# Edge weights stored scaled by their four angular factors; equivariant loop unrolled, its weight loads on SyncE, copies of rows and column numbers in PSUM

**Profile.** How to read it: one execution, slowest core, us unless ns; L and a number is a source line. 1 busy time by engine, 2 the same in 40 slices (tenths; PEclk the granted TensorE clock), 3 DMA queues, 4 the chain that set the end, 5 groups by cost and what they waited for, 6 DMA issues and landing times. The chain is left out here.

```text
span 8526.5 us, 87943 instructions
## 1 busy us (share of the span) xinstructions
PE 3078.5 (36%) x14090; PEld 2260.8 (27%) x14090; DVE 4154.4 (49%) x11814; ACT 1698.0 (20%) x5575; POOL 4826.6 (57%) x4952
## 2 busy tenths in 40 slices
PE   6988885666665400000000025555555410000000
PEld 5777774444444200000000012233333300000000
DVE  3333335545443425556567655555555613344466
ACT  0110002111110102222222115555555100000000
POOL 5666664666666355554544335555555167766655
PEclk7665567777777655555555567667677655555555
DMA  3333336655555121111111022222222122111211
GB/s 94 87 85 88 86 87 169 190 171 164 168 168 155 24 53 38 37 40 33 40 33 35 14 61 74 75 76 77 78 77 78 43 63 54 48 49 48 50 40 30
DMA packets 409459, 656.54 MB, mean 77 GB/s; under 512 B 144308, under 2 KB 244854, under 8 KB 408916
## 3 DMA queue, kind: packets, MB, share of 16 engines
q0 software_dynamic: 187184, 437.87, 19.1%
q10 hardware_dynamic: 127152, 159.46, 6.2%
q1 hardware_dynamic: 94836, 55.99, 2.5%
HBM read 555.91 MB, written 97.02 MB: 77 GB/s over the span
## 5 line engine op out<-in xcount | busy, mean ns | idle before, releaser
L1315 POOL DMA_INDIRECT mb_rows<-x_tab,mb_idx x906 | 856.9, 946 | 841.3 <-ACT mb_ps L1364 568.6
L1640 POOL DMA_INDIRECT eq_frow<-f_tab,srcS x880 | 858.1, 975 | 754.3 <-DVE eq_msg L1779 434.3
L810 POOL DMA_INDIRECT s_rows<-y_split,srcS x880 | 869.2, 988 | 542.9 <-issue 226.7
L496 POOL DMA_INDIRECT s_rows<-in_x,srcS x880 | 861.9, 979 | 464.6 <-issue 255.1
L1958 POOL DMA_INDIRECT gt_rows<-h_tab,gt_idx x906 | 878.6, 970 | 430.5 <-issue 286.2
L1702 PE MATMUL eq_ps<-eq_msg,eq_onehot 128*128 128x320 f32 x1760 | 838.7, 644 | 708.5 <-DVE eq_onehot L202 641.3
L1662 ACT ACTIVATE eq_pb<-eq_wrow 128x64 f32<-128x64 f32 (+1 forms) x3520 | 894.4, 335 | 751.0 <-issue 434.3
L1690 PE MATMUL eq_ps<-ident,eq_x 128*128 128x128 f32 x49 | 13.9, 287 | 2072.2 <-DMA eq_m<-in_L_gnn_W_l_D 2072.2
L1702 PEld LDWEIGHTS eq_ps<-eq_msg,eq_onehot 128*128 128x128 f32 x1760 | 472.9, 282 | 1074.2 <-DVE eq_acc L1787 780.8
L990 DVE TENSOR_TENSOR s_agg<-s_agg,s_ps 128x256 f32 x880 | 369.7, 420 | 698.4 <-DMA s_es<-in_side 363.0
L883 PE MATMUL s_ps<-s_onehot,s_rows 128*128 128x128 bf16 x5280 | 525.5, 262 | 474.6 <-issue 281.4
(11 more groups left out here) (432 smaller groups left out, 6187.7 us busy)
## 6 DMA issues: line engine op xcount, KB each, us to landing
eq_wrow<-w_tab ACTq DMA_DIRECT2D x223, 264.0 KB
w_tab<-s_wrow ACTq DMA_DIRECT2D x220, 264.0 KB
s_es<-in_side ACTq DMA_DIRECT2D x220, 136.0 KB
mb_rows<-x_tab,mb_idx POOLq DMA_INDIRECT x906
gt_rows<-h_tab,gt_idx POOLq DMA_INDIRECT x906
s_rows<-in_x,srcS POOLq DMA_INDIRECT x880
s_rows<-y_split,srcS POOLq DMA_INDIRECT x880
eq_frow<-f_tab,srcS POOLq DMA_INDIRECT x880
```

What stands on the lines that cost most here:

```text
L496: pool.indirect_dma_start(rows[:, n % SLOTS, :], None, a["x"], bass.IndirectOffsetOnAxis(ap=s["srcS"][:, n:n + 1], axis=0)).then_inc(gathe ...
L810: pool.indirect_dma_start(rows[:, n % SLOTS, :], None, t["ys"], bass.IndirectOffsetOnAxis(ap=s["srcS"][:, n:n + 1], axis=0)).then_inc(gath ...
L1315: pool.indirect_dma_start(rows[:, r, n, :], None, t["x1"], bass.IndirectOffsetOnAxis(ap=idx[:, r, n:n + 1], axis=0)).then_inc(gathered[r][ ...
L1640: pool.indirect_dma_start(frow[:, n % SLOTS, :], None, t["f"], bass.IndirectOffsetOnAxis(ap=s["srcS"][:, n:n + 1], axis=0)).then_inc(gathe ...
```

**Starting point.**

| what | value |
|---|---|
| median of 3 runs | 8512.21 us |
| the profiled execution: its own time | 8528.38 us |
| its span | 8526.5 us |
| busy PE / DVE / ACT / POOL | 3078.5 / 4154.4 / 1698.0 / 4826.6 us |
| mean DMA share at 1500 to 1700 us (second SAGE loop) | 0.63, 190 GB/s |
| mean DMA share at 5300 to 5900 us (equivariant loop) | 0.27, 76 GB/s |

**Task.**

```python
h = SILU_NORM * jax.nn.silu(edge_scalars @ (W_fc1 / 8.0))
weight = h @ (W_fc2 / 8.0)
f0, f1 = fctp_scalar(x0, x1, node_attr, W_l1_0, W_l1_1, MUL)
g0, g1 = f0[edge_src], f1[edge_src]
e0, e1 = edge_attr[:, :1], edge_attr[:, 1:]
outA = wA * g0 * e0
outB = wB * jnp.einsum('euk,ek->eu', g1, e1) / SQRT3
outC = (wC * g0)[..., None] * e1[:, None, :]
outD = wD[..., None] * g1 * e0[..., None]
mA, mB, mC, mD = (seg(outA) * inv, seg(outB) * inv, seg(outC) * inv, seg(outD) * inv)   # segment sums by dst
```

**Modification.** The two SAGE loops now scale the weights when they evict them: 16 instructions of ScalarE in a body instead of one, 256 numbers stored per edge instead of 132, `wrow` with 2 buffers instead of 4, and VectorE's copy of the factors is gone. Their sums rotate over 3 PSUM banks instead of 4; a fourth holds the column numbers that the one-hots are compared with. VectorE's loop of the first SAGE is unrolled.

In `equivariant` SyncE loads each weight tile by a DMA of its own. ScalarE copies the gathered rows of a quad into PSUM, and that copy frees GpSimd's slots. VectorE multiplies loaded weights by the copied rows. The sums rotate over 4 banks instead of 8. All loops are unrolled.

```diff
-WW = D + 4
+WW = 2 * D
+WBUFS = 2

+def scaled_weights(act, wrow, ps, es, w_ready):
+    for n in range(WB):
+        for f in range(4):
+            lo = n * P + (64 if f else 0)
+            last = act.activation(wrow[:, n, 64 * f:64 * f + 64], ps[:, lo:lo + 64], ACT.Copy,
+                                  scale=es[:, 2 * P + 4 * n + f:2 * P + 4 * n + f + 1])
+    last.then_inc(w_ready, 1)
...
 # sage_first, ScalarE (the same in sage_second)
-                if k >= BUFS:
-                    act.wait_ge(w_out[h], 16 * (k // BUFS))
-                act.activation(wrow[:, h, :, 0:D], ps[:, 7, :].rearrange("p (n d) -> p n d", n=WB), ACT.Copy,
-                               scale=SILU_NORM / 8).then_inc(w_ready, 1)
+                if k >= WBUFS:
+                    act.wait_ge(w_out[k % WBUFS], 16 * (k // WBUFS))
+                scaled_weights(act, wrow[:, k % WBUFS], ps[:, 7], es[:, h], w_ready)
...
-                act.wait_ge(e4_ready, k + 1)
...
 # sage_first, TensorE (the same rotation in sage_second)
-                    pe.wait_ge(added, n + 1)
-                    pe.matmul(ps[:, u % 4, P:P + 1], onehot[:, u], s["ones"][:, 0:1], start=True, stop=True)
-                    pe.matmul(ps[:, u % 4, 0:P], rows[:, slot], onehot[:, u], start=True, stop=True).then_inc(step_done, 1)
+                    pe.wait_ge(added, n + 2)
+                    pe.matmul(ps[:, n % 3, P:P + 1], onehot[:, u], s["ones"][:, 0:1], start=True, stop=True)
+                    pe.matmul(ps[:, n % 3, 0:P], rows[:, slot], onehot[:, u], start=True, stop=True).then_inc(step_done, 1)
...
 # both SAGE loops and equivariant, VectorE
+            dve.tensor_copy(iota, s["iota"][:]).then_inc(iota_in, 1)
+            dve.wait_ge(iota_in, 1)
...
-def load_weights(eng, t, wrow, q, r, first):
-    e = eng.snap(4 * q - first).with_bounds(min_val=0, max_val=WTILES - 4)
-    return eng.dma_start(wrow[:, r].rearrange("p n f -> p (n f)"), t["w"][:, bass.ds(e * WW, 4 * WW)])
+def load_weights(eng, s, t, wrow, q, w_row_in):
+    tiles = node_tiles(eng, s, q)
+    for u in range(4):
+        e = eng.snap(4 * q + u - tiles[u]).with_bounds(min_val=0, max_val=WTILES - 1)
+        eng.dma_start(wrow[:, q % 4, u], t["w"][:, bass.ds(e * WW, WW)]).then_inc(w_row_in[q % 4], 16)
...
 # equivariant, SyncE
+            for q in range(QUADS):
+                if q >= 4:
+                    sp.wait_ge(msg_ready, q - 1)
+                load_weights(sp, s, t, wrow, q, w_row_in)
...
 # equivariant, GpSimd
-                    pool.wait_ge(msg_ready, q - 3 + 2)
+                    pool.wait_ge(fr_ready, q - 3)
...
 # equivariant, ScalarE
-            with act.Fori(0, QUADS // 4) as i:
-                for r in range(4):
-                    tiles = node_tiles(act, s, 4 * i + r)
-                    act.wait_ge(msg_ready, 4 * i + r + 1)
-                    act.wait_ge(w_row_in[r], 16 * i + 16)
-                    for u in range(4):
-                        at = act.snap(u + tiles[0] - tiles[u]).with_bounds(min_val=0, max_val=u) if u else 0
-                        for f in range(4):
-                            lo = 0 if f == 0 else 64
-                            last = act.activation(pb[:, r % 2, u, f].rearrange("p c w -> p (c w)"),
-                                                  wrow[:, r, bass.ds(at, 1), lo:lo + 64].rearrange("p o f -> p (o f)"),
-                                                  ACT.Copy, scale=wrow[:, r, bass.ds(at, 1), D + f])
-                    last.then_inc(pb_ready, 1)
...
+            for q in range(QUADS):
+                r, i = q % 4, q // 4
+                for u in range(4):
+                    act.wait_ge(gathered[4 * r + u], 16 * i + 16)
+                if q >= 2:
+                    act.wait_ge(msg_ready, q + 1)
+                act.copy(ps[:, 4 + q % 2], frow[:, 4 * r:4 * r + 4].rearrange("p u d -> p (u d)")).then_inc(fr_ready, 1)
...
 # equivariant, TensorE
+            for q in range(QUADS):
+                r = q % 2
+                pe.wait_ge(onehot_ready, q + 1)
+                pe.wait_ge(msg_ready, q + 3)
+                for u in range(4):
+                    pe.wait_ge(added, 4 * q + u + 5)
+                    pe.matmul(ps[:, u, 0:MC], onehot[:, 4 * r + u], msg[:, r, u], start=True, stop=True).then_inc(step_done, 1)
...
 # equivariant, VectorE: message
                 if part == 0:
                     dve.wait_ge(step_done, 4 * q + 4)
-                    dve.wait_ge(pb_ready, q + 5)
-                    for u in range(4):
-                        dve.wait_ge(gathered[4 * r + u], 16 * i + 16)
+                    dve.wait_ge(fr_ready, q + 1)
+                    dve.wait_ge(w_row_in[r], 64 * i + 64)
...
+                p4, mm = wrow[:, r].rearrange("p u (k c w) -> p u k c w", k=4, c=2), msg[:, q % 2]
+                f4 = ps[:, 4 + q % 2].rearrange(by, u=4, w=32)
```

More of the change, by code:

```diff
@@ L166, in build @@
     return nc
[L169 to L186, removed]
 def broadcast(ap, shape, axis):
@@ L193, in node_tiles, with one_hot @@
 def node_tiles(eng, s, i4):
-    word = eng.value_load(s["stepT"][0:1, bass.ds(i4, 1)], min_val=0, max_val=(1 << 24) - 1)
+    word = eng.value_load(s["stepT"][0:1, i4:i4 + 1], min_val=0, max_val=(1 << 24) - 1)
     return [eng.snap((word >> (6 * n)) & 63).with_bounds(min_val=0, max_val=TILES - 1) for n in range(4)]
-def one_hot(dve, s, onehot, b, half):
+def one_hot(dve, s, onehot, b, half, iota):
     four = [P, 4, P]
-    return dve.tensor_tensor(onehot[:, 4 * half:4 * half + 4], broadcast(s["iota"][:], four, 1),
-                             broadcast(s["dstS"][:, bass.ds(4 * b, 4)], four, 2), ALU.is_equal)
+    return dve.tensor_tensor(onehot[:, 4 * half:4 * half + 4], broadcast(iota, four, 1),
+                             broadcast(s["dstS"][:, 4 * b:4 * b + 4], four, 2), ALU.is_equal)
 def setup(nc, a, t, s):
@@ L439, in sage_first @@
         ea_in = [sem(f"ea_in{b}_") for b in range(BUFS)]
-        w_out = [sem(f"w_out{b}_") for b in range(BUFS)]
+        w_out = [sem(f"w_out{b}_") for b in range(WBUFS)]
         erow_out = [sem(f"erow_out{b}_") for b in range(BUFS)]
-        e4_ready = sem("e4_ready")
         h_psum, h_ready, w_psum, w_ready = sem("h_psum"), sem("h_ready"), sem("w_psum"), sem("w_ready")
@@ L488, in _ @@
                 sp.wait_ge(es_in[b], 16 * len(range(b, BODIES + AHEAD, BUFS)))
-                sp.wait_ge(w_out[b], 16 * len(range(b, BODIES, BUFS)))
+            for b in range(WBUFS):
+                sp.wait_ge(w_out[b], 16 * len(range(b, BODIES, WBUFS)))
         @block.gpsimd
@@ L619, in one_hots, with add @@
                 dve.wait_ge(step_done, 4 * b + 4 + CREDIT - U)
[L620 to L624, removed]
+                one_hot(dve, s, onehot, b, half, iota).then_inc(onehot_ready, 1)
+            def add(n, tile):
+                dve.wait_ge(step_done, n + 1 + CREDIT)
+                dve.wait_ge(added, n + 4)
                 into = agg[:, bass.ds(tile, 1), :].rearrange("p o n -> p (o n)")
-                dve.tensor_tensor(into, into, ps[:, u % 4, 0:P + 1], ALU.add).then_inc(added, 1)
-            def body(k, i, h, whole):
-                later = not isinstance(i, int) or i > 0
+                dve.tensor_tensor(into, into, ps[:, n % 3, 0:P + 1], ALU.add).then_inc(added, 1)
+            for k in range(BODIES):
+                h, i = k % BUFS, k // BUFS
                 for u in range(U):
@@ L882, in steps @@
                             at = part * HID + f * P
-                            last = pe.matmul(ps[:, u % 4, half(f)], rows[:, slot, at:at + P], onehot[:, u],
+                            last = pe.matmul(ps[:, n % 3, half(f)], rows[:, slot, at:at + P], onehot[:, u],
                                              start=(part == 0), stop=(part == 2))
@@ L1738, in _ @@
             dve.wait_ge(w_in, 16 * 22)
-            do(dve.tensor_scalar(fscale[:], attr[:], 1.0 / 32.0 ** 0.5, None, ALU.mult))
+            do.put(dve.tensor_scalar(fscale[:], attr[:], 1.0 / 32.0 ** 0.5, None, ALU.mult))
+            do(dve.tensor_scalar(wscale[:], attr[:], SILU_NORM / 8 / 32.0 ** 0.5, None, ALU.mult))
             do(dve.tensor_scalar(m2[:, 0], m2[:, 0], rowscale[:], None, ALU.mult))
@@ L1782, in add @@
-            def add(q, r, u, tile):
-                n = 4 * q + u
+                    dve.tensor_tensor(to(slice(P, P + 96)), p4[:, :, 1:4, 0], f4[:, :, 0].unsqueeze(2).broadcast_to(wide), ALU.mult)
+                else:
+                    dve.tensor_tensor(to(slice(P + 96, MC)), p4[:, :, 0, 0].unsqueeze(2).broadcast_to(wide), f4[:, :, 1:4],
+                                      ALU.mult).then_inc(msg_ready, 1)
+            def add(n, tile):
                 dve.wait_ge(step_done, n + 1 + 8)
@@ L1786, in add @@
                 into = acc[:, bass.ds(tile, 1), :].rearrange("p o c -> p (o c)")
-                dve.tensor_tensor(into, into, ps[:, 4 * (r % 2) + u, 0:MC], ALU.add).then_inc(added, 1)
-            def turn(i, r, ahead):
-                q = 4 * i + r
```

(26 more changed lines are left out.)

94 lines of the change are left out of this document (29 added, 65 removed).

**Predicted.** The prediction took a cycle through ScalarE to bound the equivariant loop, with GpSimd binding after the change. Its sum was 8512 - 350 (equivariant loop) + 40 (SAGE loops) = 8202, say 8200 us, range 8090 to 8350 us.

**After the run.** New time over old: 1.021, so slower.

| what | before | changed |
|---|---|---|
| median, 8 runs each, same chip | 8515.05 us | 8695.41 us (8680.83 to 8705.21) |
| ratio | | 1.021, 95% interval 1.0197 to 1.0222 |
| the profiled execution: its own time, its span | 8528.38, 8526.5 us | 8700.28, 8698.5 us |
| busy PE / DVE / ACT / POOL | 3078.5 / 4154.4 / 1698.0 / 4826.6 us | 3098.3 / 4113.9 / 1538.9 / 4730.4 us |
| moved by DMA | 656.54 MB | 769.02 MB |

The account below looks back on a forecast made before the run.

Parts of the forecast that it names:

- ScalarE's 4.1 us of scaling a quad bound the loop: Equivariant loop: a cycle through ScalarE sets 6.95 us a quad; the change removes the scaling, leaving one copy of about 0.6 us.
- VectorE has 4.7 us of work a quad: Equivariant loop: VectorE keeps at most 4 x 0.482 + 4 x 0.694 = 4.7 us a quad.
- GpSimd then binds: Equivariant loop after the change: 1.24 us a gather, 4.95 us a quad against 6.95, saving 440 us over 880 gathers.
- The term of -350 us: Equivariant loop: net saving forecast, 440 us from GpSimd's pace less 90 us taken off.
- 90 us off for four banks, VectorE's slack and bigger traffic: Equivariant loop: deduction from the 440 us for little VectorE slack, half as many banks for sums, and larger weight loads.
- should stay off the path: SAGE loops: 3.5 us more ScalarE work in a body of 11.8 us, with ScalarE mostly idle, was to cost no time.
- three banks and 55 MB of stores together +40 us: Both SAGE loops: three banks instead of four and 55 MB more stores, estimated to cost 40 us together.
- The strongest slower case: SAGE loops: 3.5 us of scaling on every body's path, 220 x 3.5 = 770 us, about 8930 us; chance of slower 0.05.

**Why the prediction was wrong.**

The prediction was 8200 us (8090 to 8350) and 0.92 for faster; the kernel took 8695.41 us, ratio 1.021 to the kernel before. The main cause: in the changed kernel GpSimd's gathers come in long back-to-back runs, 10.5 on average against 4.5 before, and late in such a run many register instructions of SyncE and VectorE take 0.7 us instead of 0.04 us. The weight loads, four a quad with computed addresses, came late, and most of the expected gain of the loop was lost to that. With a pause of 1.43 us ahead of each quad's gathers added, and nothing taken away, no run was longer than four gathers and the ratio fell from 1.0323 to 1.0026 on one chip (chips differ: the changed kernel stands at 1.021 on the one of the result and at 1.032 on this one). Which part of the change made the runs long, the scaling gone or the slots freed earlier by the copy, was not isolated.

Step by step:

- **ScalarE's 4.1 us of scaling a quad bound the loop, and the change removes it: the removal held, the bound was only part of the story.** One copy of 589 ns a quad is left, and ScalarE is busy 49.5 of 600 us instead of 347.3. But the scaling filled 4.1 of a quad's 6.95 us; ScalarE's register instructions over 0.4 us took another 328 us over the loop, 1.5 us a quad by their sum. The same slowing was thus in the trace of before, on the engine that issued the loads there.
- **VectorE has 4.7 us of work a quad: held.** Its adds and widest messages kept their durations (480 and 685 ns; 482 and 694 before).
- **"GpSimd then binds", at 1.24 us a gather, 4.95 us a quad: this step failed.** The gather takes 0.94 us plus a gap of 0.30 us as read, but the loop ran at 1.79 us a gather. The term of -350 us came out as +38 us (1522.9 to 1560.8 us), 388 of the 495 us by which the forecast missed. The sum had no line for SyncE's issuing. Undisturbed it would not have needed one: a quad of loads takes 3.8 us, under 4.95. In a run of gathers the median distance of two loads is 3.6 us at 5 to 8 us of the run's age and 5.0 beyond 12, against 0.73 undisturbed, and SyncE waited for a semaphore for 0.2 us in 1200: it set the pace. Four kernels price it. With constant addresses for SyncE the loop took 1394.5 us, where a kernel on the same chip, changed only in how far GpSimd may be ahead, took 1629.5. On a chip where the loop as changed took 1625 us, constants for VectorE's tile numbers alone gave 1539 us and both together 1319 us. A single load a quad gave 1404 us on the first of these chips, like four with constant addresses, so the transfers were not the limit; the DMA share was 0.38.
- **90 us off for four banks, VectorE's slack and bigger traffic.** Not priced singly. With both register costs gone the loop still took 1319 us, where 4.95 us a quad would be 1089. In that trace VectorE's message waits 3.4 to 14.2 us in about one quad of four, 439 us in all, and the recorded signals of TensorE stand up to 5.7 us behind its last matmul; it looks like late signals, but it was not isolated.
- **The scaling in the SAGE loops "should stay off the path", three banks and 55 MB of stores together +40 us: too small.** The loops grew by 134.8 us (90.2 + 44.6). With four banks, and the column numbers back in SBUF, their gathers took 179 us less on another chip, and the kernel stood at 1.0134: the missing bank is the largest part. In the first loop the ring of sums had given TensorE its slack against VectorE's adds (its wait for them in 1000 us is 143.9 us with three banks and 26.1 with four on that chip). In the second loop that wait did not fall (202.2 and 221.9), so there the way of the gain is open. With the 16 scalings replaced by 2 wide copies they took 88 us less, so the scaling was not off the path, though no wait of TensorE for ScalarE shows in the rows; how it acts is open. The two do not add up. The larger stores were not tried alone.
- **The strongest slower case, the scaling on the path of every SAGE body, 8930 us:** right side, wrong place. It would have been 770 us in the SAGE loops; it was 88, and the larger loss was in the loop that looked safe.

What slows a register instruction beside a run of gathers was not found. Seen is only that the share of those over 0.4 us grows with the age of the run, on SyncE from 0.04 in the first 3 us to 0.70 beyond 12 us. The unrolling of the loops was not tried alone, but the kernel with pauses has the same straight code and no register instruction over 0.4 us on VectorE, and before the change ScalarE had 485 of them in a loop that was not unrolled, so straight code alone is not the cause.

**What to carry to other kernels.**

Taking work off the slowest engine of a loop can let the others run in longer bursts: before the next engine's pace is put in the sum, ask what that engine does to the others at full pace, and read the queue of every engine that issues, register instructions included, as a cost per transfer. If a chain of indirect DMAs can run long, addresses and tile numbers that are constants, or a short pause between groups of gathers, can be worth more than the engine time they touch. Here the pause only brought the kernel back to the time of before (1.0026); constants for addresses and tile numbers, which give wrong sums in this program, reached 0.9961. A bank of a PSUM ring is slack for the engine that fills it; its price is to be looked for in the waits, not in the instructions.

**What the runs showed of the hardware that was not expected.**

- In back-to-back gathers of 128 rows of 512 bytes (one every 1.25 us), single register instructions (ALU, move, assert) of SyncE and VectorE go from under 0.05 us to about 0.7 us, more often the longer the run lasts; late in a run SyncE issues a load every 3.6 to 5.0 us (medians) instead of every 0.73 us. In short runs it is rarer, not gone: with pauses, in runs of four, 0 of VectorE's 3043 were over 0.4 us but 230 of SyncE's 4830; before the change, in runs of 4.5 on average, 58 of VectorE's 5151 and 485 of ScalarE's 7520, the engine that issued the loads. The Trainium skill, page "DMA: Bandwidth & Descriptors", section "SWDGE vs HWDGE vs iDMA", states of VectorE locking GpSimd out of its descriptor state that "HWDGE-issued DMAs are immune to that interference". The slowing seen here goes the other way, from GpSimd's gathers to the loads that SyncE issues, and for it the measured 0.73 against 3.6 to 5.0 us decides.
- In the equivariant loop a gather took 975 ns on average before and 943 ns after, at medians of 947 and 944 ns: 87 of 880 before were over 1000 ns, up to 1462, and none after was over 985. Before, VectorE's one-hots and messages read both inputs from SBUF; after, one of the two comes from PSUM. The Trainium skill, page "SBUF — State Buffer", section "Who interferes with whom", says that a VectorE instruction with two SBUF inputs contends with a GpSimd instruction that reads SBUF, and that one with at most one SBUF input, outside the 2-port modes, does not; the trace agrees in direction. So do the SAGE loops on one chip: with the one-hots' column numbers back in SBUF 51 and 61 of 880 gathers were over 1000 ns, with them in PSUM 1 and 12. The 32 ns are worth 28 us over 880 gathers at most, and gave nothing here, since GpSimd was not the limit.
- The same pair of programs stood at 1.021 on one chip and at 1.0323 (1.0284 to 1.0363) on another, and the changed kernel's equivariant gathers at 1560.8 and 1632.5 us. What differs between the chips was not looked into.
